# A two-layer decoder on one core: convolution fused with the following norm, dense causal projections, and the step as one row of the state projection

### What does this kernel compute?

```python
# block 1: state-space layer
u = conv4(x @ Wu) + conv_b;  u = u * silu(x @ Wz)          # 512 channels
proj = u @ x_proj_w.T                                       # 1 + 16 + 16 columns
delta = softplus(proj[..., :1] @ dt_proj_w.T + dt_proj_b);  B, C = proj[..., 1:17], proj[..., 17:]
h = exp(A * exp(delta)) * h + B * exp(delta) * u;  y = h @ C + D * u
# block 4: causal linear attention, 16 heads of 16
phi_q, phi_k = relu(q) + 1e-3, relu(k) + 1e-3
out_i = phi_q_i . cumsum(phi_k v^T) / (phi_q_i . cumsum(phi_k));  then Wo, norm, gelu MLP
# block 5: top-k cross attention, FiLM, long convolution, MLP
x = layernorm(x_text) * (1 + gate * scale_in) + gate * shift_in
y = conv(x, K) + x * D_skip                                 # causal, 256 long, by transforms
y = y * (1 + gate * scale_out) + gate * shift_out
xt = x_text + y
xt = xt + gelu(layernorm(xt) @ W1 + b1) @ W2 + b2;  return layernorm(xt)
```

### What was edited?

In block 1 the step's column is appended to the 32 state columns (33 rows of one product), and the 128-fold projection is dropped; the copied step row is spread over 128 partitions by one matmul with a row of ones. In block 4 the weights are unpadded, so two heads share 32 rows; ScalarE copies each key block twice, multiplied by a 0/1 column per partition, so that in each copy every second head's rows are zero. In block 5 the skip weight is added to the real part of the kernel's transform, the product buffer is doubled, the residual is added to the FiLM shift on GpSimd, and statistics, normalisation and transposes of the norm run inside the convolution's stage. The weights of the feed-forward layer are loaded during that stage, partly into the space of the pooled context.

```diff
-    def project: for dst, w, m in ((PP, WBC, 2 * DS), (DP, WD, P)):
-                     for c in range(NCH): ins = pe.matmul(dst[0:m, :], w[:, c, :], ...)
+    def project: for c in range(NCH): ins = pe.matmul(PP[0:NBC, :], WBC[:, c, :], ...)   # NBC = 33
+    def spread_step(g):
+        pe.wait_ge(bc_read, g + 1)
+        row = slice(2 * DS, NBC)
+        pe.matmul(DP[:], ident[row, ONES:ONES + P], BC[row, g * G4:(g + 1) * G4], start=True, stop=True,
+                  tile_position=(2 * DS, 0)).then_inc(step_ready, 1)
...
+    if g and c == 2: copy_rows(g - 1)          # VectorE, was at the head of split_rows
```

```diff
-            QT = s1.sb("QT", [P, LC, T])                      # LC = 4
-            KT = s1.sb("KT", [P, LC, T])
+            QT = s1.sb("QT", [P, LQ, T])                      # LQ = 2
+            KB_ = s1.sb("KB_", [P, LQ, T])
+            KT = s1.sb("KT", [P, PAR, LQ, T])                 # PAR = 2
...
-                for W, OUT, phi in ((WQ, QT, phi_out), (WK, KT, phi_or_zero(KEPS))):
-                    for c in range(LC):
+                for W, OUT in ((WK, KB_), (WQ, QT)):
+                    for c in range(LQ):
...
+            def both_sides(act, n):
+                    for side in range(PAR):
+                        act.activation(KT[:, side, c, tok], KB_[:, c, tok], ACT.Copy, scale=SIDE[:, side:side + 1])
```

```diff
-                        ch.link(v.tensor_tensor(z, YP[:, h], xd, ALU.add))
-                        v.sem_inc(y_read, 1)
-                        ch.link(v.scalar_tensor_tensor(z, fo[:, :, 0:D], 1.0, z, ALU.add, ALU.mult))
-                        ch.link(v.tensor_tensor(z, z, fo[:, :, D:2 * D], ALU.add))
-                        ch.link(v.tensor_tensor(z, z, tiles(X, pr)[:, :, h, :], ALU.add))
+                    v.scalar_tensor_tensor(z, fo[:, :, 0:D], 1.0, YP[:, h], ALU.add, ALU.mult).then_inc(y_read, 1)
+                    ch.link(v.tensor_tensor(z, z, fo[:, :, D:2 * D], ALU.add))
+                    # then bn_stats and bn_aggr of the two tiles; apply(m - 1): reciprocal, two tensor_scalar
...
+                forward(0)
+                for pr in range(NP):
+                    if pr + 1 < NP:
+                        forward(pr + 1)
+                    inverse(pr)
+                    if pr:
+                        turn(2 * pr - 2)                      # four transposes each
+                        turn(2 * pr - 1)
+                turn(2 * NP - 2)
+                turn(2 * NP - 1)
...
-            norm_only(nc, "s4ln2", Z, FO[:, :, 0:D], XT, ident, scale=LN[:, 0, :], bias=LN[:, 1, :], ...)
```

More of the change, by code:

```diff
@@ L163, in add_row, with products @@
     return pool.tensor_tensor(x[:], x[:], row[:].rearrange("p (o d) -> p o d", o=1).to_broadcast([P, NT, D]), ALU.add)
-def products(nc, name, jobs, loads, dve_only=False, ahead=(), beside=None, evictor_needs=()):
+def products(nc, name, jobs, loads, dve_only=False, ahead=(), beside=None, evictor_needs=(), follow=None):
     with Stage(nc, name) as st:
@@ L219, in _ @@
                         evacuate(act, out, bank(n, out)).then_inc(even_read, 1)
+                    elif follow:
+                        act.wait_ge(odd_read, n + 1)
+                        follow(act, n)
             @block.vector
@@ L494 @@
 DI, DS, DC = 512, 16, 4
+NBC = 2 * DS + 1
 NCH = DI // P
@@ L536, in stage_mamba @@
                 proj_ready = s2.sem("proj_ready")
+                step_ready = s2.sem("step_ready")
                 bc_read = s2.sem("bc_read")
@@ L583, in project @@
                                 pe.wait_ge(bc_read, g)
+                            for c in range(NCH):
+                                ins = pe.matmul(PP[0:NBC, :], WBC[:, c, :], group(U, c, g), start=(c == 0), stop=(c == NCH - 1))
+                            ins.then_inc(proj_ready, 1)
+                        def spread_step(g):
+                            pe.wait_ge(bc_read, g + 1)
+                            if g:
                                 pe.wait_ge(exp_ready, g * NCH)
[L585 to L588, removed]
+                            row = slice(2 * DS, NBC)
+                            pe.matmul(DP[:], ident[row, ONES:ONES + P], BC[row, g * G4:(g + 1) * G4], start=True, stop=True,
+                                      tile_position=(2 * DS, 0)).then_inc(step_ready, 1)
                         for g in range(NG):
@@ L603, in _ @@
                                 ins.then_inc(uz_ready, 1)
+                            if g:
+                                spread_step(g - 1)
                         project(NG - 1)
+                        spread_step(NG - 1)
                     @block.scalar
@@ L656, in _ @@
                                 v.tensor_tensor(group(U, c, g), cv, SIL[:, n % 2, :], ALU.mult).then_inc(gated, 1)
+                                if g and c == 2:
+                                    copy_rows(g - 1)
                             if g:
                                 split_rows(g - 1)
+                        copy_rows(NG - 1)
                         split_rows(NG - 1)
@@ L1674 @@
 LHC = LH // LC
+LQ = LH * LD // P
+PAR = LC // LQ
 PHI_EPS = 1e-3
@@ L1680, in phi_out @@
     return v.tensor_scalar(out, product, 0.0, PHI_EPS, ALU.max, ALU.add)
[L1683 to L1686, removed]
 def mlp(nc, name, XT, W1, B1, HT, func, loads, base, B2, ahead):
@@ L1887, in stage_performer @@
                 tok = slice(g * G4, (g + 1) * G4)
-                for W, OUT, phi in ((WQ, QT, phi_out), (WK, KT, phi_or_zero(KEPS))):
-                    for c in range(LC):
-                        jobs.append((OUT[:, c, tok], [(W[:, k, c * P:(c + 1) * P], XT[:, k, tok]) for k in range(KD)], phi))
+                for W, OUT in ((WK, KB_), (WQ, QT)):
+                    for c in range(LQ):
+                        jobs.append((OUT[:, c, tok], [(W[:, k, c * P:(c + 1) * P], XT[:, k, tok]) for k in range(KD)], phi_out))
+            def both_sides(act, n):
+                g, c = divmod(n, 2 * LQ)
+                if g < T // G4 and c < LQ:
+                    tok = slice(g * G4, (g + 1) * G4)
+                    for side in range(PAR):
+                        act.activation(KT[:, side, c, tok], KB_[:, c, tok], ACT.Copy, scale=SIDE[:, side:side + 1])
             def value_out(v, out, product):
@@ L1901, in stage_performer @@
                 jobs.append((KF[:, q, :], [(WK_[:, i, q, :], KB[:, i, :]) for i in range(LO // LB)], by_channel))
-            products(nc, "pfproj", jobs, loads, dve_only=True, ahead=[mlp_loads], beside=late, evictor_needs=[loads])
+            products(nc, "pfproj", jobs, loads, dve_only=True, ahead=[mlp_loads], beside=late, evictor_needs=[loads], follow=both_sides)
             performer_core(nc, ident, QT, KT, VA, MASK, X1)
@@ L1998, in _ @@
                         r = slice(h * LPAD, (h + 1) * LPAD)
-                        pe.matmul(SC[:, h, 0:S], KT[r, c, b * S:b * S + P], QT[r, c, b * S:(b + 1) * S], start=True, stop=True,
+                        keys, queries = KT[r, c % PAR, c // PAR], QT[r, c // PAR]
+                        pe.matmul(SC[:, h, 0:S], keys[:, b * S:b * S + P], queries[:, b * S:(b + 1) * S], start=True, stop=True,
                                   tile_position=(h * LPAD, 0))
-                        ins = pe.matmul(SC[:, h, S:S + P], KT[r, c, b * S + P:(b + 1) * S], QT[r, c, b * S + P:(b + 1) * S], start=True, stop=True,
+                        ins = pe.matmul(SC[:, h, S:S + P], keys[:, b * S + P:(b + 1) * S], queries[:, b * S + P:(b + 1) * S], start=True, stop=True,
                                         tile_position=(h * LPAD, 0))
@@ L2077, in stage_s4d @@
         FO = st.sb("FO", [P, NT, 2 * D])
+        CW = st.sb("CW", [P, 2 * KD * HID])
+        CTT = CW[:].rearrange("p (k t) -> p k t", k=KD)
+        W1 = CW[:, 0:KD * HID].rearrange("p (k n) -> p k n", k=KD)
+        W2 = CW[:, KD * HID:2 * KD * HID].rearrange("p (c d) -> p c d", c=NHID)
+        B1 = st.sb("B1", [P, 1, NHID])
+        B2 = st.sb("B2", [P, D])
+        LN = st.sb("LN", [P, 2, KD])
+        GB = st.sb("GB", [P, 2, D])
+        mlp_loads = Loads(nc, "s4mlp", [(LN[:], io["L1_xattn_ffn_ln"]), (W1, io["L1_xattn_W1"].rearrange("(k p) n -> p k n", p=P)),
+                                        (B1[:], io["L1_xattn_b1"]), (W2, io["L1_xattn_W2"].rearrange("(k p) n -> p k n", p=P)),
+                                        (B2[:], io["L1_xattn_b2"]), (GB[:], io["L1_xattn_norm_out"])])
         with Stage(nc, "s4c") as s0:
@@ L2437, in topk_attention, with s4d_convolve @@
     inputs.free()
-def s4d_convolve(nc, DFT, INV, SK, KF, X, Z, FO, loads):
+def s4d_convolve(nc, DFT, INV, SK, KF, X, Z, FO, XT, ident, LN, loads, next_loads):
     NP = B // 2
     with Stage(nc, "cv") as st:
-        MM = st.sb("MM", [P, 4, 2, D])
+        MM = st.sb("MM", [P, 2, 4, 2, D])
         YF = st.sb("YF", [P, 2, NF, 2, D])
-        XD = st.sb("XD", [P, 4, D])
+        raw = st.sb("raw", [P, 2 * NP, 2, 6])
+        MV = st.sb("MV", [P, 2 * NP, 2, 2])
```

(119 more changed lines are left out.)

51 lines of the change are left out of this document (19 added, 32 removed).

### Where does the old version spend its time?

One profiled execution on the slowest core, in us unless ns is written; L12 is line 12 of the kernel. 1 busy time (PEld: TensorE's weight loads), 2 busy tenths in 40 slices (PEclk: granted clock), 3 DMA queues, 4 the chain that ended last, 5 costly groups with the idle time before them and its releaser, 6 DMA issues. The chain is left out here.

```text
span 2485.2 us, 34016 instructions
## 1 busy us (share of the span) xinstructions
PE 2177.0 (88%) x12318; PEld 1487.9 (60%) x12318; DVE 1639.0 (66%) x4179; ACT 986.8 (40%) x2077; POOL 889.1 (36%) x513
## 2 busy tenths in 40 slices
PE   8788888998996897699896888869888899999997
PEld 3355555633663897366474444336655788888886
DVE  6699999713656112546327997541479788888886
ACT  2498988512855331315424776032100312112210
POOL 0298888102532984214102655431401210111110
PEclk9899999999998899799998898979899999999998
DMA  3121111000005575300101000030030000000001
GB/s 102 44 81 47 51 48 51 2 11 0 1 1 193 207 239 174 101 1 2 58 0 41 1 1 1 1 117 0 1 136 1 3 1 1 1 1 1 1 1 34
DMA packets 63803, 109.34 MB, mean 44 GB/s; under 512 B 12498, under 2 KB 44115, under 8 KB 61973
## 3 DMA queue, kind: packets, MB, share of 16 engines
q1 hardware_dynamic: 62100, 102.98, 12.6%
q0 software_dynamic: 1536, 4.20, 0.5%
HBM read 94.19 MB, written 12.98 MB: 43 GB/s over the span
## 5 line engine op out<-in xcount | busy, mean ns | idle before, releaser
L749 POOL TENSOR_TENSOR XT<-mamba_DU,scan_BS 128x1024 f32<-128x1024 f32 x128 | 299.0, 2364 | 148.4 <-DMA scan_BS<-mamba_rows 110.8
L878 DVE TENSOR_TENSOR_SCAN scan_H<-scan_AB,XT 128x512 f32<-128x512 f32 x256 | 296.3, 1209 | 8.1 <-POOL XT L749 4.8
L3022 PE MATMUL ex_HP<-XT,pe_DOWN 128*128 128x256 f32 x1024 | 249.9, 391 | 6.3 <-PEq L2758 5.5
L3053 PE MATMUL ex_OP<-pe_UP,ex_GH 128*128 128x256 f32 x1024 | 231.5, 380 | 0.0
L3083 ACT ACTIVATE ex_GH<-ex_HP 128x512 f32<-128x512 f32 x128 | 76.4, 598 | 380.8 <-PE ex_HP L3022 346.1
L763 PEld LDWEIGHTS scan_TP<-ident,scan_H 128*128 128x128 f32 x1024 | 120.1, 142 | 157.2 <-DVE scan_H L878 81.2
L808 ACT ACTIVATE scan_AB<-mamba_E,mamba_AA 128x510 f32<-128x510 f32 x256 | 198.7, 776 | 37.9 <-DVE scan_H L878 33.5
L3022 PEld LDWEIGHTS ex_HP<-XT,pe_DOWN 128*128 128x128 f32 x1024 | 194.5, 195 | 31.9 <-issue 5.7
L3053 PEld LDWEIGHTS ex_OP<-pe_UP,ex_GH 128*128 128x128 f32 x1024 | 194.3, 190 | 25.9
L772 PE MATMUL scan_YT<-mamba_BC,ident 128*128 128x512 f32 x384 | 198.5, 599 | 4.1 <-ACT scan_YS L824 2.3
L763 PE MATMUL scan_TP<-ident,scan_H 128*128 128x128 f32 x1024 | 147.7, 278 | 45.8 <-DVE scan_H L878 45.8
(11 more groups left out here) (449 smaller groups left out, 4535.3 us busy)
## 6 DMA issues: line engine op xcount, KB each, us to landing
moe_W<-in_L_ffn_w SPq DMA_DIRECT2D x32, 1024.0 KB, 7.6
scan_BS<-mamba_rows SPq DMA_DIRECT2D x64, 256.0 KB, 3.2
pe_DOWN<-in_L_ffn_down SPq DMA_DIRECT2D x1, 4096.0 KB, 12.6
pe_UP<-in_L_ffn_up SPq DMA_DIRECT2D x1, 4096.0 KB, 22.7
moe_dispatch<-moe_BOTH SPq DMA_DIRECT2D x1, 2560.0 KB, 14.2
experts_XE<-moe_dispatch SPq DMA_DIRECT2D x16, 160.0 KB, 2.4
moe_answers<-experts_YE SPq DMA_DIRECT2D x16, 160.0 KB, 3.4
XT<-in_xT SPq DMA_DIRECT2D x4, 512.0 KB, 5.6
```

What stands on the lines that cost most here:

```text
L749: pool.tensor_tensor(BU[:, r % 2, cs], tokens(DU, cs, r // DS), row, ALU.mult).then_inc(bu_ready, 1)
L878: v.tensor_tensor_scan(H[:, r % 2, c], AB[:, n % 2, :], BU[:, r % 2, c], 0.0, ALU.mult, ALU.add).then_inc(h_ready, 1)
L3022: ins = pe.matmul(HP[:, n % 2, a, :], DOWN[:, k, 2 * q + a, :], XT[:, k, b * BLK:(b + 1) * BLK], start=(k == 0), stop=(k == KD - 1))
L3053: ins = pe.matmul(OP[:, m % 2, 0:D], GH[:, b % 2, j, a * P:(a + 1) * P], UP[:, j, :], start=(j == 0), stop=(j == J2 - 1))
```

### How long did it take before?

| quantity | value |
|---|---|
| median of 3 runs | 2488.77 us |
| the profiled execution, own time | 2487.0 us |
| its span | 2485.2 us |
| PE busy | 2177.0 us (88%) |
| DVE busy | 1639.0 us (66%) |
| ACT busy | 986.8 us (40%) |
| POOL busy | 889.1 us (36%) |
| mean granted TensorE clock | 0.945 |

### What happened to the run time?

The edit saved 2.5% of the run time.

The changed kernel took 2426.76 us (median of 4 runs, 2424.43 to 2428.77), the kernel before beside it 2488.73 us: a ratio of 0.9749, 95% interval 0.9733 to 0.9764, or 62 us less. The prediction was 2430 us. First the head of the page after: span, then busy time, share and instructions of each engine (PEld is TensorE loading weights).

The account below looks back on a forecast made before the run. TensorE was taken to bound all three stages, with VectorE becoming the limit in the state-space input after the change. Savings of 9 + 27 + 23 = 59 us took 2488.77 to about 2430 us, between 2420 and 2444.

Parts of the forecast that it names:

- Projections: Performer queries and keys, bounded by TensorE: dense weights halve the products of four groups, about 55 us to 27 us.
- the masked key copies stay hidden on ScalarE: Performer projections: two masked key copies go to ScalarE, 16 at 0.75 us make 12 us and stay hidden.
- Convolution: Convolution and norm: 93 us falls to 70, four pairs following TensorE at about 64 plus 6 lead and tail; saves 23.
- most of the gain is the separate norm: Convolution and norm: of the 23 us saved, most is the norm's separate stage.
- State-space input: State-space layer's input: one matmul replaces four; 2.5 us for each of three groups and 1.5 for the tail, 9 in all.
- a shorter projection leaves VectorE as the limit: State-space input: a group gets about 2.8 us shorter on TensorE, but VectorE becomes the limit, so only about 2.5 booked.
- The way to end slower: Convolution: eight pairs of turns each stall TensorE 7.88 us, losing 63 us, giving 2493 us; slower by over 0.2%: chance 0.02.

### Why was the prediction right, and where its terms were off?

The prediction was 59 us less, to 2430 us; measured were 62 us less. The main cause of the 62 us is two stages of about equal weight. The performer's queries and keys were about three quarters of a stage that TensorE bounds (55 of 74.6 us), and dense weights halve them: 74.62 to 48.63 us from the first projection to the first score, and with the padded layout put back alone the kernel took 2454.7 us. The convolution with its norm went from 95.47 to 68.51 us, and with that alone put back the kernel took 2454.0 us. Each is worth 26 to 28 us by itself. By these times the two make 55 of the 62 us, and some 7 are left for the third part, the step row, which was not put back alone.

Projections, booked at 27 us, half of the 7.03 plus 7.03 us that the eight products of each of four groups took: right, 26.0 in the two profiles. That the masked key copies stay hidden on ScalarE was right: 0.67 us each, and the last ends 19 us before the core needs it.

Convolution, booked as 93 us falling to 70 with TensorE as the limit: the pace was right, 68.5 us. The term was undersized by 4 us: 2.3 because the row taken for the start, at 1559.44, lay inside the stage, whose first transform began at 1557.14, and 1.5 because the new stage ends sooner than booked. The remark that most of the gain is the separate norm was wrong. With the reworked convolution kept (second product buffer between VectorE and GpSimd, fewer vector passes) and the norm in a stage of its own, the stretch took 76.25 us, so of 27 us the rework gave 19.2 and the fusion, coming second, 7.7. What this account of the gain left out is that TensorE itself stood still inside the old convolution: 10.58 us before the last inverse transform and 2.04 us before a forward one, and the products behind these waits took 9.32 and 5.40 us where 7.03 and 3.70 are usual. With the rework these waits are gone. The second buffer matters in the fused stage too: with a single one the stretch took 77.76 us, 9.25 more, and longer than the 76.25 of the rework without the fusion. The fusion without the rework was not run, so 19.2 and 7.7 hold in this order only.

State-space input, booked at 9 us, 2.5 for each of three groups and 1.5 for the end: the most mis-sized term. Against the one profile of the kernel before, the stage gave 2.9 us in the profiled run of the changed kernel and 5.8 to 7.2 in five profiles of other kernels that make the same copy at the same place. The step that failed is that a shorter projection leaves VectorE as the limit, at a price of 0.3 us a group. What came in its place is a wait that the sum did not have. The row of ones spreads a copied row, and VectorE makes that copy after the third channel block, so TensorE waits 1.25 us for it in every group, and afterwards it sometimes runs products at a lower clock (0.66 over 5 us). A group took 20.0 us without such a fall and 21.75 with it, where it took 21.5 before: 1.5 us less, or 0.2 more, instead of 2.5 less. With the copy made one channel block earlier the wait was gone, TensorE was busy all of the time (10.00 of 10.00 us, VectorE 9.43), and a group took 18.73 us, 2.8 less than before, as the prediction had it for TensorE alone. The stage took 91.65 us, 8.1 less than before and close to what was booked.

The way to end slower, turns in TensorE's queue that stall it for 7.88 us each, did not come: in the changed kernel TensorE waits less than 1 us before any of them. With a single product buffer one such stall appeared, of 6.76 us, so the danger was real, and the second buffer keeps it away.

The whole came closer (59 booked, 62 measured) than its terms, and that part is luck: 2 to 6 us too much for the first stage and 4 too little for the third nearly cancel.

### What carries over to other kernels?

When a product is replaced by a copy and a small matmul, cost the place of the copy in its engine's order, not only the durations: here 2.6 us saved for each group on TensorE shrank by a wait of 1.25 us, and making the copy one channel block earlier took the wait away. When a norm is fused into a stage, look for the places where the engine that keeps the pace must wait for the norm's result, and give the engine that makes it slack (a second buffer). Look for idle time of that engine inside the old stage before putting the gain down to the stage that goes away. And take the start of a stage from a view that begins before it: a row at the edge of a view can be the rest of a longer one.

### What did the runs show of the hardware?

A spread over 1 row and one over 33 rows of 512 columns took the same 1.12 us. After TensorE's wait of 1.25 us for the copied row and that matmul, the granted clock of the next 5 us was 0.66 in the changed kernel, at other times 1.00 with the same code; no run here shows what decides it.

VectorE passes between buffers in SBUF, the on-chip memory, got longer beside GpSimd. The addition of the shift took 0.69 us with GpSimd idle and 0.82 to 1.56 us beside it, two normalisations 0.74 and 1.52 us, and GpSimd's own addition 2.80 us where 2.34 is usual. Timeline of GpSimd and VectorE in the kernel after:

```profile
1559.64 1.26 POOL L2565 TENSOR_TENSOR cv_YF<-cv_MM 128x512 f32<-128x512 f32 x1
1559.89 1.56 DVE L2617 TENSOR_TENSOR s_Z<-s_Z,s_FO 128x512 f32<-128x512 f32 x1
1560.87 2.80 POOL L2551 TENSOR_TENSOR s_FO<-s_FO,X 128x1024 f32<-128x1024 f32 x1
1562.61 1.52 DVE L2631 TENSOR_SCALAR s_FO<-s_Z,cv_MV,cv_RS 128x256 f32<-128x256 f32 x2
...
1564.76 0.69 DVE L2617 TENSOR_TENSOR s_Z<-s_Z,s_FO 128x512 f32<-128x512 f32 x1
1566.61 0.74 DVE L2631 TENSOR_SCALAR s_FO<-s_Z,cv_MV,cv_RS 128x256 f32<-128x256 f32 x2
```

The Trainium skill, "SBUF — State Buffer", section "Who interferes with whom", says that a vector instruction with two SBUF inputs contends with a GpSimd instruction that reads SBUF, and that the port pair which they share is an exclusive lock. The rows agree: the addition, with both inputs in SBUF, ended at 1561.45, 0.55 us after the GpSimd instruction ahead of it ended at 1560.90. In the changed kernel four such additions began 0.99, 1.52, 0.25 and 0.25 us after an instruction of GpSimd, and each ended 0.55 us after that instruction's end, which fits waiting for its end and not sharing. The normalisations waited too: they ended 0.46 us after GpSimd's addition of 2.80 us, and with the single product buffer 0.48 us after one of 2.33 us. A vector pass with one input in SBUF and one in PSUM, the accumulators of TensorE, took its usual 0.69 us beside GpSimd (at 1559.17).
